# Last sequence of a fused adapter-to-attention kernel: row factors formed before the last P times V, projection and store in halves

**Profiler page.** One profiled execution on the slowest core, in us unless ns is written; L12 is line 12 of the kernel. 1 busy time (PEld: TensorE's weight loads), 2 busy tenths in 40 slices (PEclk: granted clock), 3 DMA queues, 4 the chain that ended last, 5 costly groups with the idle time before them and its releaser, 6 DMA issues.

```text
span 921.1 us, 18266 instructions
## 1 busy us (share of the span) xinstructions
PE 859.3 (93%) x5712; PEld 665.7 (72%) x5797; DVE 740.4 (80%) x2371; ACT 729.5 (79%) x1904; POOL 236.6 (26%) x236
## 2 busy tenths in 40 slices
PE   9876979999999999999999999999999999999987
PEld 8564657777777777777777777777777777777666
DVE  8767798888898888788898898788898898865542
ACT  2134879889798879979798878979798888977763
POOL 2232223332222313332123323232132323120000
PEclk9996999999999999999999999999999999999999
DMA  9827473744456453744446462744446452646400
GB/s 258 237 69 185 142 192 93 196 121 117 136 155 164 134 156 98 208 122 125 138 143 157 137 166 82 194 143 138 133 131 172 118 165 91 189 133 168 142 12 23
DMA packets 133082, 130.90 MB, mean 142 GB/s; under 512 B 18265, under 2 KB 123481, under 8 KB 132969
## 3 DMA queue, kind: packets, MB, share of 16 engines
q1 hardware_dynamic: 101616, 112.02, 42.9%
q10 hardware_dynamic: 31370, 17.71, 6.9%
HBM read 112.61 MB, written 17.07 MB: 141 GB/s over the span
## 4 chain that ended last, share of the span: by engine, by line
PE 57%; ACT 20%; DVE 8%; issue 3%; POOL 0%; ACTq 0%; DVEq 0%
PE ff_ps L1368 11%; PE ff_ps L1349 8%; PE PT_ps L1404 7%; ACT Pr L1083 5%; PE G L1154 5%; PE scores_ps L1389 4%; PE G L1146 4%; PE ctx_ps L1426 3%; DVE bias L928 3%; ACT L1083 3%; PE scores_ps L1386 2%; ACT ffT L1069 2%; ACT tanh L1065 2%; PE ff_ps L1335 2%; ACT PT L1096 2%
## 5 line engine op out<-in xcount | busy, mean ns | idle before, releaser
L1083 ACT ACTIVATE Pr<-bias,nmax 128x256 f32<-128x256 f32 x512 | 255.8, 506 | 35.3 <-DVE nmax L928 34.6
L928 DVE CUSTOM_DVE_ANT_0 bias<-scores_ps,bias 128x256 f32<-128x256 f32 x512 | 194.0, 419 | 48.2 <-PE scores_ps L1389 26.7
L1096 ACT ACTIVATE PT<-PT_ps 128x512 f32<-128x512 f32 x256 | 152.4, 596 | 50.9 <-PE PT_ps L1404 46.3
L1404 PE MATMUL PT_ps<-ident,Pr 128*128 128x128 f32 x1024 | 156.0, 274 | 7.8 <-ACT Pr L1083 7.8
L566 POOL TENSOR_TENSOR rstd<-var,half_neg 128x2 f32<-128x2 f32 (+1 forms) x64 | 43.4, 678 | 388.6 <-DVE var L691 244.5
L1404 PEld LDWEIGHTS PT_ps<-ident,Pr 128*128 128x128 f32 x1024 | 119.9, 141 | 16.6 <-ACT Pr L1083 13.0
L1349 PE MATMUL ff_ps<-ctxT,w 128*128 128x256 f32 x480 | 117.2, 387 | 13.0 <-ACT ffT L1069 10.7
L1368 PE MATMUL ff_ps<-w,ffT 128*128 128x256 f32 x480 | 113.1, 381 | 0.3 <-DVE ffT L905 0.3
L1349 PEld LDWEIGHTS ff_ps<-ctxT,w 128*128 128x128 f32 x480 | 86.3, 190 | 33.0 <-ACT ffT L1069 16.3
L1389 PE MATMUL scores_ps<-k_stack,q_stack 96*128 96x256 bf16 x512 | 99.3, 275 | 6.1 <-issue 2.1
L1083 ACT ACTIVATION_READ_ACCUMULATOR Pr<-bias,nmax 128x1 f32 x512 | 100.5, 196 | 0.0
(11 more groups left out here) (223 smaller groups left out, 1649.0 us busy)
## 6 DMA issues: line engine op xcount, KB each, us to landing
bias<-in_fside_Bx16xSxS_dram SPq DMA_DIRECT2D x256, 256.0 KB, 3.2
part_dram<-front ACTq DMA_DIRECT2D x32, 384.0 KB, 2.8
q_stack<-part_dram SPq DMA_DIRECT2D x32, 192.0 KB, 3.8
k_stack<-part_dram SPq DMA_DIRECT2D x32, 192.0 KB, 3.7
F<-in_x_dram SPq DMA_DIRECT2D x16, 256.0 KB, 3.7
ada<-rows_dram SPq DMA_DIRECT2D x16, 256.0 KB, 4.6
q_stack<-part_dram SPq DMA_DIRECT2D x32, 128.0 KB, 3.7
k_stack<-part_dram SPq DMA_DIRECT2D x32, 128.0 KB, 3.7
```

The lines of the kernel that those rows point to most:

```text
L928: nc.vector.tensor_tensor_reduce(out=t, in0=SP_[:, n % 2, q * S:(q + 1) * S], in1=t, scale=-1.0, scalar=BIG, op0=ALU.add, op1=ALU.min, acc ...
L1083: ins = nc.scalar.activation(Pr[:, n % PR, q, :], bias[:, n // CH % RING, 2 * (n % CH) + q, :], ACT.Exp, bias=nmax[:, n, q:q + 1], scale=-1.0,
L1096: nc.scalar.activation(PT[:, m % BATCH, :, :].rearrange("p c q -> p (c q)"), TP[:, m % 2, :], ACT.Identity).then_inc(pt_ok, 1)
L1404: ins = pe.transpose(TP[:, m % 2, c * S + q * P:c * S + (q + 1) * P], Pr[:, m % PR, q, c * P:(c + 1) * P], ident[:, :])
```

**Timings so far.**

| what | value |
| --- | --- |
| time, median of 3 runs | 924.31 us (923.58 to 925.27) |
| the profiled execution, its time | 923.14 us |
| the profiled execution, its span | 921.1 us |
| TensorE matmul busy | 859.3 us (93%) |
| VectorE busy | 740.4 us (80%) |
| ScalarE busy | 729.5 us (79%) |
| GpSimd busy | 236.6 us (26%) |
| TensorE busy from 889.0 to 893.0 us | 3.26 of 4.00 us |
| TensorE busy from 893.0 to 898.1 us | 4.32 of 5.10 us |
| TensorE busy from 898.1 to 903.5 us | 4.10 of 5.40 us |
| TensorE busy from 903.5 to 908.8 us | 5.26 of 5.30 us |
| TensorE busy from 908.8 to 917.6 us | 8.80 of 8.80 us |
| TensorE busy from 917.6 to 921.1 us | 0.02 of 3.50 us |
| granted TensorE clock in all these stretches | 1.00 |

**Computes.**

```python
        probs = jax.nn.softmax(scores, axis=-1).astype(v.dtype)
        ctx = jnp.einsum('bhqk,bhkd->bhqd', probs, v)
        ctx = ctx.transpose(0, 2, 1, 3).reshape(B, S, D)
        x = x + (ctx @ Wo + bo)
        h = _ln(x) * g2 + beta2
        ff = _gelu2(h @ W1 + b1) @ W2 + b2
        return x + ff
```

**Modification.** Group 3 is the last eight heads of the last sequence, group 2 the eight before them. For the last sequence only:

- GpSimd spreads the reciprocals of group 2 by themselves, TensorE turns them, and VectorE makes the first half of `ctxT` (c = 0) while heads are still running.
- The reciprocals of group 3 are taken as soon as the last exponential is done, spread, turned, and copied from PSUM to SBUF (`end_factor`). VectorE then multiplies the last P times V straight out of its PSUM bank into the second half of `ctxT`; the copy to `ctxU` falls away.
- The projection is made in two halves of its contraction: the matmuls with c = 0 stand ahead of the last P times V, those with c = 1 behind it.
- The last `w2` goes through its pieces with the token half `t` as the outer loop, each half is counted, and each half of the output is added and stored by itself.

```diff
-AT_LAST = {"ctx_spread": (23.25, 35.25), "ctx": (20.5, 41.25), "ctx_scale": (20.5, 38.5), "wo": (22, 46),
+AT_LAST = {"ctx_spread": (23.25, 34.5), "ctx": (20.5, 30.75), "ctx_scale": (20.5, 30.75), "wo": (22, 33.75),
...
+AT_END = {"rinv": 33, "spread": 36, "ctx": 33.5, "factor": 34, "wo": 35}
...
 # GpSimd
+                    if ends(j, b):
+                        pool.wait_ge(ctx_ok, LEAD + GROUPS * j + 3)
+                        pool.nop(nofuse=True)
+                        nc.gpsimd.tensor_copy(end_spread[:, 0:S], window(rinv[:, 2, :, :], 0, [[1, 2 * GROUP], [0, DH]])
+                                              ).then_inc(spread_ok, 1)
+                        continue
...
+                if at_end("spread", j, n):
+                    pool.wait_ge(end_rinv_ok, 1)
+                    nc.gpsimd.tensor_copy(end_spread[:, S:2 * S], window(rinv[:, 3, :, :], 0, [[1, 2 * GROUP], [0, DH]])
                                           ).then_inc(spread_ok, 1)
...
 # VectorE
+                    if ends(j, b):
+                        nc.vector.tensor_tensor(ctxT[:, 0, mine], bank("ctx", j, b)[:, 0, :], ctxU[:, 0, mine], ALU.mult
+                                                ).then_inc(ctxT_ok, 1)
+                        continue
...
+                if at_end("rinv", j, n):
+                    dve.wait_ge(prob_ok, LEAD + PAIRS * HEADS)
+                    nc.vector.reciprocal(rinv[:, 3, :, :], rsum[:, 3, :, :]).then_inc(end_rinv_ok, 1)
+                if at_end("factor", j, n):
+                    dve.wait_ge(ctx_tr, 2 * PAIRS + 1)
+                    nc.vector.tensor_copy(end_factor, GF[0][:, 1, :]).then_inc(end_factor_ok, 1)
...
-                    for t in range(2):
-                        ins = nc.vector.tensor_tensor(half[:, t, :], END_W2[t], half[:, t, :], ALU.add)
-                    ins.then_inc(out_ok, 1)
+                    nc.vector.tensor_tensor(half[:, 0, :], END_W2[0], half[:, 0, :], ALU.add).then_inc(out_ok, 1)
+                    dve.wait_ge(w2_mm, 2 * PAIRS + 1)
+                    nc.vector.tensor_tensor(half[:, 1, :], END_W2[1], half[:, 1, :], ALU.add).then_inc(out_ok, 1)
...
+                if j == PAIRS - 1 and g == GROUPS - 1:
+                    dve.wait_ge(end_factor_ok, 1)
+                    nc.vector.tensor_tensor(ctxT[:, 1, S:2 * S], CP[:, 0:S], end_factor, ALU.mult).then_inc(ctxT_ok, 1)
+                    return
...
 # ScalarE
+                    if ends(j, b):
+                        act.dma_start(x_out[j, :, 2:3, :], x5b[:, 2:3, :]).then_inc(stored[b], 16)
+                        act.wait_ge(out_ok, LEAD + 2 * PAIRS + 1)
+                        act.dma_start(x_out[j, :, 3:4, :], x5b[:, 3:4, :]).then_inc(stored[b], 16)
+                        continue
...
 # TensorE
+                    if ends(j, b):
+                        for t in range(2):
+                            ins = pe.transpose(GF[0][:, 0, t * P:(t + 1) * P], end_spread[:, t * P:(t + 1) * P], ident[:, :])
+                        ins.then_inc(ctx_tr, 1)
+                        continue
...
+                if at_end("ctx", j, n):
+                    pe.wait_ge(ctxT_ok, 2 * PAIRS)
+                    pe.wait_ge(spread_ok, 2 * PAIRS + 1)
+                    for t in range(2):
+                        ins = pe.transpose(GF[0][:, 1, t * P:(t + 1) * P], end_spread[:, S + t * P:S + (t + 1) * P], ident[:, :])
+                    ins.then_inc(ctx_tr, 1)
+                if at_end("wo", j, n):
+                    pe.wait_ge(ctxT_ok, 2 * PAIRS + 1)
+                    for t in range(2):
+                        ins = pe.matmul(GF[1][:, t, :], ctxT[:, 1, S + t * P:S + (t + 1) * P], wo[:, 1, :],
+                                        start=False, stop=(t == 1))
+                    ins.then_inc(wo_mm, 1)
                 for b in seqs("wo", j, n):
                     pe.wait_ge(ctxT_ok, 2 * j + b + 1)
+                    if ends(j, b):
+                        for t in range(2):
+                            pe.matmul(GF[1][:, t, :], ctxT[:, 0, S + t * P:S + (t + 1) * P], wo[:, 0, :],
+                                      start=(t == 0), stop=False)
+                        continue
...
-                        for f in (2 * piece, 2 * piece + 1):
-                            for t in range(2):
+                        for t in range(2):
+                            for f in (2 * piece, 2 * piece + 1):
                                 ins = pe.matmul(END_W2[t], end_ffT[:, f, t * P:(t + 1) * P], w2[:, f, :],
                                                 start=(f == 0), stop=(f == FB - 1))
-                        if piece == STEPS - 1:
-                            ins.then_inc(w2_mm, 1)
+                            if piece == STEPS - 1:
+                                ins.then_inc(w2_mm, 1)
```

More of the change, by code:

```diff
@@ L244, in adapter_to_attention_kernel @@
         x5b = x5
+        end_spread = p_a0[1][:, :, :].rearrange("p c n -> p (c n)")
+        end_factor = p_b0[1][:, 0, :]
         end_ffT = qs[:, 0:H * S].bitcast(F32).rearrange("p (f n) -> p f n", f=FB)
@@ L322, in adapter_to_attention_kernel @@
             sem(n) for n in ("x5b_ok", "w1_mm", "tanh_ok", "ff_ok", "w2_mm", "out_ok"))
+        end_rinv_ok, end_factor_ok = sem("end_rinv_ok"), sem("end_factor_ok")
         done = {n: sem(f"{n}_links") for n in ("front", "back")}
@@ L419, in pieces, with at_end @@
             return [(b, m) for b in range(2) for m in range(len(slot(step, j, b))) if slot(step, j, b)[m] == n]
+        def at_end(step, j, n):
+            return j == PAIRS - 1 and AT_END[step] == n
         def later(j):
@@ L1125, in _ @@
             for b in range(2):
-                act.wait_ge(stored[b], 16 * PAIRS)
+                act.wait_ge(stored[b], 16 * (PAIRS + b))
         @block.tensor
```

**Forecast.** TensorE was taken to bound the end behind the last exponential. Gains of 1.35 us at the norm's turn, 0.35 us from an earlier last store and 0.35 us from its halved bytes sum to 2.05 us: 922.2 us, 80% between 921.3 and 923.4.

**Outcome.** The edit hardly moved the run time (-0.31%).

The change made the kernel faster. Over 20 runs of each, the median is 921.39 us (918.88 to 923.49) against 923.44 us (921.4 to 927.46) for the kernel before. The ratio is 0.9969, with a 95% interval from 0.9956 to 0.9981. The forecast, 922.2 us against the three-run median of 924.31 us, is a ratio of 0.9977: a smaller gain, though the interval holds it. The medians differ by 2.05 us and the means, 923.90 and 921.00 us, by 2.90 us, because four of the 20 executions of the kernel before took 926.76 to 927.46 us and none of the changed kernel took over 923.49 us.

What follows compares the result with a forecast made beforehand.

Steps and rivals of the forecast that it cites:

- the sum of what reaches the end: Gains expected at the end of the span: 1.35 us, 0.35 us and 0.35 us, together 2.05 us, giving 922.2 us.
- Its largest term: After the last exponential, TensorE's queue reaches the norm's turn at 900.4 instead of 901.77 us; 1.35 us reach the end.
- The term for the half store: Behind the last store's issue: carrying half the bytes, it takes an estimated 0.35 us less than 2.66 us.
- The path that the forecast described: TensorE from 891.5 us: turn, half projection, P times V, wait for multiply, half projection, three w2 pieces, until 900.4 us.
- The forecast that TensorE's queue, and no longer the norm, sets when the norm is turned: After the last projection: norm ready near 898.8 us, TensorE's queue free only at 900.4 us, so the queue sets the turn.
- Two new waits: TensorE after the last exponential: waits before the second turn, starting near 891.5 us, and 0.5 us for the multiply.
- the first part: Reciprocal and spread taken off the path behind P times V, half the projection put before it; 1.35 us reach the end.
- The last store comes forward 0.35 us: Behind the last matmul: one of two additions of 0.41 us is hidden, bringing the last store forward 0.35 us.
- The early turn and multiply of group 2, while heads are still running, fall into slack: Before the last exponential: group 2's early turn and multiply fit into slack between heads; no size given.
- The strongest way to end slower: New handovers between ScalarE, VectorE, GpSimd and TensorE stall TensorE before P times V 3 us more: 925.3 us; slower by over 0.2%: 0.04.
- the stated range: Whole kernel: predicted time between 921.3 and 923.4 us with 80% confidence.

**Why the prediction fell short.**

The main cause of the measured gain is that TensorE, which bounds the end, rests less around the last P times V. Between the last exponential and the moment when ScalarE takes up the turned norm, 1.54 us fell away. TensorE's waits there were 0.74, 0.78 and 0.22 us before and are 0.17 and 0.55 us after, 1.02 us less; 0.22 us is the turn of the norm (its transposition by TensorE), which became shorter; the other 0.3 us is spread over TensorE's remaining steps. The kernel with early row factors and halved projection alone ended its stretch after the last exponential in 29.09 us against 30.68 us before, 1.59 us less; the kernel with the halved additions and stores alone gave 0.75 us; both together give 2.30 us, or 0.25% of 923.4 us. The ratio over the timed runs, 0.9969 (0.9956 to 0.9981), holds that figure.

The step that failed is the sum of what reaches the end, 2.05 us, where the traces have 2.30 us. Its largest term, 1.35 us for the row factors and the projection, counted only how much sooner TensorE comes to the turn of the norm and put nothing for the turn itself. It measured 1.54 us. The term for the half store, 0.35 us, measured 0.43 us. The path that the forecast described is the one in the trace.

- **The forecast that TensorE's queue, and no longer the norm, sets when the norm is turned: right, and tested.** The forecast let the norm come 3 us earlier and said that only 1.35 us of it would reach the end. The norm came 2.83 us earlier. With two idle copies ahead of it, it was ready 0.91 us later and the stretch stayed at 28.33 us against 28.38; with five it delayed the turned norm by 1.00 us.
- **Two new waits, one ahead of the turn of group 3's factors, which starts near 1.1 us after the last exponential, and one of 0.5 us for the multiply: right in kind, and close in sum partly by luck.** The turn starts 892.91 - 892.02 = 0.89 us after the last exponential, the wait for the multiply is 0.55 us, the projection ends 4.84 us after it (4.7 forecast), and the matmuls ahead of the norm's turn end 10.02 us after it (9.98 forecast). But the turn of the factors added 0.41 us where 0.2 was forecast, and the second half of the projection 1.13 us where 0.9 was. The start that came 0.19 us sooner made up for less than half of that. And the forecast's own terms add up to 9.85 us, not 9.98.
- **1.35 us of the first part reach the end: short by 0.19 us.** The forecast moved the start of the norm's turn and left its length alone. The start moved 1.33 us by the chains of work that ended last. The turn itself also became shorter. Before, TensorE stood waiting for the norm, and matmuls and weight loads of the turn both start at 901.77 us; after, the first weight load starts at 901.67 us, under the last matmul of `w2`, and the turn adds 0.45 us to the chain instead of 0.67. The Trainium skill's page "TensorE: Matmul & The Clock Gate", section "Step-by-step: what each phase is for", says that TensorE pulls a weight load ahead of matmuls in flight; by that rule a matmul that didn't have to wait for its data hides its load, and the trace agrees, with these 0.22 us.
- **The last store comes forward 0.35 us: right** (0.33 us). **Half the bytes end 0.35 us sooner: 0.43 us.** From the last issue to the end it is 2.23 us, and 2.24 us in the kernel with the halved additions and stores alone; with the whole store it is 2.66 us, and 2.61 us in the kernel that has everything but these. Halving the bytes took a sixth off. The Trainium skill's page "DMA: Bandwidth & Descriptors", section "Anatomy of one DMA — SWDGE (gpsimd) path", puts a fixed cost of about 2 us on every transfer whatever its size, measured for transfers that GpSimd issued; that most of the time doesn't shrink with the bytes agrees with these rows.
- **The early turn and multiply of group 2, while heads are still running, fall into slack: right.** At an exponential just ahead of the early spread (it ends at 879.71 us before, 881.30 us after) the changed kernel is 1.59 us behind; at the last exponential, with spread, turn and multiply of group 2 in between, it is 1.60 us behind.
- **The strongest way to end slower, 3 us of stalls in the chain of small handovers, didn't come.** How close it lay is seen in the kernel whose reciprocals wait for P times V: its waits of 0.93 and 1.05 us made the last half of the projection 1.26 us later, and the clock then fell for another 1.69 us; that stretch is 31.32 us, longer than before the change.
- **The absolute time** was counted down from 924.31 us, the median of three runs; that of 20 runs of the same kernel is 923.44 us, 0.87 us lower. The measured median, 921.39 us, lies at the low edge of the stated range, and 0.9969 of 923.44 us is 920.6 us, below it. The terms of the sum were short by 0.25 us (2.05 against 2.30 us); the base and the scatter of the runs make up the rest. That the medians differ by 2.05 us, the very sum that was forecast, is luck: the terms behind it measured 2.30 us.

What stays open: the ratio stands for 2.9 us, and the traces account for 2.30 us. The difference goes with the four executions of the kernel before at 926.76 us and more: without them its mean is 923.11 us, 2.11 us above that of the changed kernel. Whether the change makes such executions rarer, or 20 executions happened to hold none, isn't shown. A kernel that has the whole change and five idle copies ended its first exponential 3.97 us later than the kernel before, so a late opening is not ruled out by the change. The clock of the kernel before might also fall at the end in some of its executions, as it did in two kernels with longer waits (late reciprocals; five idle copies ahead of the norm); its one trace shows full clock there.

**What to carry to other kernels.**

Where one engine bounds a stretch, count its waits, and what its steps cost with and without a wait ahead of them, not the chain that became shorter: a result that is ready 2.83 us sooner was worth 1.54 us, and the rest was slack. A piece of work that can cover either of two waits belongs where it covers the longer one; with the early projection half moved behind P times V the stretch was 27.96 us instead of 28.38 us. When a change is worth less than the runs scatter, measure it from an event near it in the trace: four such stretches (28.38, 28.33, 29.09 and 29.93 us) came within 0.05 us of what was said beforehand or of each other, where the spans scattered by some 5 us. It guards against scatter ahead of the event and not behind it: two other stretches came out 1.7 us longer than expected, because the clock fell inside them.

**What the runs showed of the hardware that had not been expected.**

The granted clock fell behind short waits. In the kernel before, TensorE's waits around the projection are 0.74, 0.78 and 0.22 us, with 1.11 us more behind the norm's turn, and the clock stays full. In the kernel whose last reciprocals waited for P times V, with waits of 0.93 and 1.05 us close together, it fell behind the second; in the one with five idle copies ahead of the norm, with 0.79 us ahead of the norm's turn and 1.12 us behind it, it fell behind these; each time the windows show 0.55 to 0.60 of full over some 4 us, and the matmuls there took 1.69 us longer (7.03 against 5.34 us, 5.41 against 3.72 us). In both, the fall cost more than the waits that had been added (1.26 and 1.00 us). The kernels without these waits (the changed one, and the one with two idle copies) keep the full clock there. There is one trace of each, so how often it happens is not known, and that the waits brought it about is read from the order of events.
